# Two-layer graph attention on 8 cores: an own pass for group 6 between two half units, and a quarter of the signs made on GpSimd

### What does this kernel compute?

```python
def gat(h, wh1, wh2, adj, slope):
    e = wh1 + wh2.T                       # 8192 x 8192
    e = where(e > 0, e, slope * e)
    scores = where(adj > 0, e, -huge)
    return softmax(scores, axis=1) @ h

x1 = layernorm(x + relu(gat(x, x @ a0[:64], x @ a0[64:], adj, 0.2)))
h = x1 @ W
x2 = layernorm(x1 + elu(gat(h, h @ a1[:64], h @ a1[64:], adj, 0.01)))
```

### What does the change do?

Group 6 gets an own pass of its own (4 steps) between the two half units of group 7, and the final own pass is left with the 4 steps of group 7. The reordering of early own steps goes; the masks of the two known steps of the final pass are made after the last rows masks. In each of the 32 rows steps of the half units ScalarE makes three signs, and GpSimd makes the fourth: u is compared with -v, and the result (1 or 0) is multiplied by -1. Of the last half unit's parts, VectorE makes two copies and GpSimd one that ScalarE made.

```diff
-OWN_SETS = ((0, 1), (2, 3), (4,), (5,), (6, 7))
-OWN_AFTER = (2, 4, 5, 6)
+OWN_SETS = ((0, 1), (2, 3), (4,), (5,), (6,), (7,))
+OWN_AFTER = (2, 4, 5, 6, 7)
...
-EARLY_OWN = 2
-ORDER = [*range(FINAL - AHEAD), *range(FINAL, FINAL + EARLY_OWN), *range(FINAL - AHEAD, FINAL),
-         *range(FINAL + EARLY_OWN, len(STEPS))]
-PLACE = {t: place for place, t in enumerate(ORDER)}
+KNOWN = HALF // SB
+POOL_SIGNS = [t for t, (_, kind, g, _) in enumerate(STEPS) if kind == "rows" and UNITS[g][2] == HALF]
+SIGNS_AHEAD = 2
...
+            def fourth_signs(first, last):
+                for t in POOL_SIGNS:
+                    if first < t <= last:
+                        _, _, g, s = STEPS[t]
+                        k, block, count = UNITS[g]
+                        pool.wait_ge(masks_used, t - SIGN_SLOTS + 1)
+                        if s == 0:
+                            pool.wait_ge(row_made, 2 * (ROWS_MADE.index(k) + 1))
+                        j = step_blocks(t) - 1
+                        pool.tensor_scalar(rows_view(t, minus_slot(t))[:, j, :],
+                                           u_rows[:, k % U_SLOTS, block * P:(block + count) * P],
+                                           opposite_v[:, s * step_blocks(t) + j:s * step_blocks(t) + j + 1], -1.0,
+                                           ALU.is_lt, ALU.mult)\
+                            .then_inc(fourth_sign, 1)
...
+                    signs_to = last_step_of_batch(n + 1 - ADJ_SLOTS) + SIGNS_AHEAD if n >= BATCHES + ADJ_SLOTS else 0
+                    if n == GROUPS * BATCHES - 1:
+                        signs_to = LAST[-2] - 3
+                    fourth_signs(signs_made, signs_to)
...
-                if t == FINAL + GROUP_STEPS - 1:
+                if t == FINAL + KNOWN:
                     pe.wait_ge(h_copied, h_before(LAST_UNIT))
                     transpose(LAST_UNIT)
...
+                if t in POOL_SIGNS:
+                    blocks = range(wide_by - 1)
                 for j in range(wide_by) if blocks is None else blocks:
...
+                if t in POOL_SIGNS:
+                    dve.wait_ge(fourth_sign, POOL_SIGNS.index(t) + 2)
                 signs = lanes(minus_slot(t))
...
-            for t in range(FINAL, FINAL + EARLY_OWN):
-                make_minus(t)
-                make_plus(t)
-            for t in range(FINAL - AHEAD, FINAL):
+            for t in range(FINAL - AHEAD, FINAL + KNOWN):
                 make_minus(t)
                 make_plus(t)
             u, bs = LAST_UNIT, in_group(LAST_UNIT)
-            make_minus(FINAL + EARLY_OWN)
-            make_plus(FINAL + EARLY_OWN)
             add_parts(u)
             scale(u)
             find_alone(small[:, 5, :], bs)
             mean_if_alone(0, num, small[:, 5, :], bs)
-            make_minus(FINAL + EARLY_OWN + 1)
-            make_plus(FINAL + EARLY_OWN + 1)
             divide(bs)
...
-            make_minus(FINAL + AHEAD)
-            make_plus(FINAL + AHEAD)
             dve.wait_ge(squared, 1)
...
-            make_minus(FINAL + AHEAD + 1)
-            make_plus(FINAL + AHEAD + 1)
             multiply_plus(u)
```

More of the change, by code:

```diff
@@ L227, in build @@
         peak = sb("peak", [P, BLOCKS])
+        opposite_v = peak[:, :]
         columns = sb("columns", [P, 7])
@@ L239, in build @@
         adj_loaded = [sem(f"adj_loaded{i}") for i in range(LOADS)]
-        out_sent = sem("out_sent")
+        out_sent, fourth_sign = sem("out_sent"), sem("fourth_sign")
         own_u_scaled, own_u_spread, own_u_made = sem("own_u_scaled"), sem("own_u_spread"), sem("own_u_made")
@@ L478, in _ @@
                            7: range(15, GROUPS * BATCHES)}
+            signs_made = 0
             for c in range(1, GROUPS):
@@ L498, in _ @@
                     load(n)
+                    if n == OF_UNIT_LOADS[GROUPS - 1]:
+                        pool.wait_ge(row_exp_in, 2)
+                        pool.wait_ge(v_ready, len(X_PARTS))
+                        pool.tensor_scalar(opposite_v, uv[:, :, 1], -1.0, None, ALU.mult).then_inc(fourth_sign, 1)
+                        pool.wait_ge(fourth_sign, 1)
+                    signs_to = last_step_of_batch(n + 1 - ADJ_SLOTS) + SIGNS_AHEAD if n >= BATCHES + ADJ_SLOTS else 0
+                    if n == GROUPS * BATCHES - 1:
+                        signs_to = LAST[-2] - 3
+                    fourth_signs(signs_made, signs_to)
+                    signs_made = max(signs_made, signs_to)
                     if n in MINUS_BEHIND:
                         minus_parts(MINUS_BEHIND[n])
+            fourth_signs(signs_made, LAST[-2])
             blocks, bs = parts_of_unit(LAST_UNIT), in_group(LAST_UNIT)
@@ L513, in _ @@
                 .then_inc(last_minus, 1)
+            pool.wait_ge(last_minus, 1)
+            pool.tensor_copy(minus_1[:, blocks, 0, :], stage[:, 1, bs, :]).then_inc(last_minus, 1)
             pool.wait_ge(last_minus, 2)
@@ L580, in step @@
                     if i == 0:
-                        pe.wait_ge(masks_ready, PLACE[t] + 1)
+                        pe.wait_ge(masks_ready, t + 1)
                     first = STEPS[t][3] * wide_by
@@ L731, in sign @@
                     ins = nc.scalar.activation(rows_view(t, minus_slot(t))[:, j, :], row, ACT.Sign, bias=v)
-                if j == wide_by - 1:
+                if j == wide_by - 1 or t in POOL_SIGNS:
                     ins.then_inc(sign_ready, 1)
@@ L776, in _ @@
             nc.scalar.copy(minus_0[:, of_group(0), 0, :], stage[:, 1, :, :]).then_inc(first_high, 1)
-            for t in ORDER[:FINAL + AHEAD]:
-                n, kind, g, s = STEPS[t]
+            for t, (n, kind, g, s) in enumerate(STEPS[:FINAL + KNOWN]):
                 if t > 0:
@@ L797, in _ @@
                         nc.scalar.activation(fac_1[:, 0:2, :], fac_1[:, 0:2, :], ACT.Exp).then_inc(row_exp_out, 1)
-            for t in range(FINAL + AHEAD, FINAL + AHEAD + HALF // SB):
-                sign(t)
-            bs, plus = in_group(LAST_UNIT), plus_1[:, parts_of_unit(LAST_UNIT), :, :]
+            copy_first(LAST_UNIT)
+            bs = in_group(LAST_UNIT)
             act.wait_ge(rows_ready, LAST_UNIT + 1)
@@ L806, in _ @@
                 .then_inc(xt_copied, 1)
-            t = FINAL + AHEAD + HALF // SB
+            t = FINAL + KNOWN
             sign(t, range(SB // 2))
@@ L810, in _ @@
             sign(t, range(SB // 2, SB))
[L812 to L819, removed]
+            sign(t + 1)
             act.wait_ge(elu_in, 1)
@@ L844, in make_minus @@
                     dve.wait_ge(adj_loaded[load % LOADS], 16 * (load // LOADS + 1))
-                dve.wait_ge(sign_ready, PLACE[t] + 1)
+                dve.wait_ge(sign_ready, t + 1)
+                if t in POOL_SIGNS:
+                    dve.wait_ge(fourth_sign, POOL_SIGNS.index(t) + 2)
                 signs = lanes(minus_slot(t))
@@ L853, in make_plus @@
                     dve.wait_ge(masks_used, t - PLUS_SLOTS + 1)
-                dve.wait_ge(minus_made, PLACE[t] + 1)
+                dve.wait_ge(minus_made, t + 1)
                 tt(lanes(plus_slot(t)), adjacency(t), lanes(minus_slot(t)), ALU.bitwise_xor)\
@@ L1107, in _ @@
                     if minus_done < minus_to:
-                        make_minus(ORDER[minus_done])
+                        make_minus(minus_done)
                         minus_done += 1
                     if plus_done < min(plus_to, minus_done):
-                        make_plus(ORDER[plus_done])
+                        make_plus(plus_done)
                         plus_done += 1
@@ L1238, in _ @@
             exponents_of_unit(u)
-            make_minus(FINAL + AHEAD + 1)
-            make_plus(FINAL + AHEAD + 1)
             multiply_plus(u)
-            t, plus, rest = FINAL + AHEAD + 2, plus_1[:, parts_of_unit(u), :, :], stage[:, 0, bs, :]
-            make_minus(t)
+            t, plus, rest = FINAL + KNOWN, plus_1[:, parts_of_unit(u), :, :], stage[:, 0, bs, :]
+            dve.wait_ge(last_product, 1)
+            nc.vector.tensor_copy(plus[:, :, 0, :], rest).then_inc(last_plus, 1)
             dve.wait_ge(last_plus, 1)
             tt(rest, rest, plus[:, :, 0, :], ALU.subtract).then_inc(last_rest, 1)
+            dve.wait_ge(last_rest, 1)
+            nc.vector.tensor_copy(plus[:, :, 1, :], rest).then_inc(last_plus, 1)
+            make_minus(t)
             make_plus(t)
-            dve.wait_ge(last_rest, 1)
             dve.wait_ge(last_plus, 2)
```

### What did one profiled run look like?

How to read it: one execution, slowest core, us unless ns; L and a number is a source line. 1 busy time by engine, 2 the same in 40 slices (tenths; PEclk the granted TensorE clock), 3 DMA queues, 4 the chain that set the end, 5 groups by cost and what they waited for, 6 DMA issues and landing times.

```text
span 853.0 us, 21810 instructions; the slowest of 8 cores (846.6 to 853.0 us)
## 1 busy us (share of the span) xinstructions
PE 724.7 (85%) x9383; PEld 696.7 (82%) x9383; DVE 632.3 (74%) x1097; ACT 661.0 (77%) x723; POOL 159.1 (19%) x215
## 2 busy tenths in 40 slices
PE   1379899887877889899979879999999978898993
PEld 0279799886877879899969869899998978897992
DVE  4499988647576577976776377885989458999887
ACT  2487799866767779888868768978998876998962
POOL 3476411002011120110210020110202012021011
PEclk9999999999999999999999999999999999999997
DMA  8989999999999999999999999999999999999700
GB/s 144 86 75 76 88 84 87 88 87 88 87 88 87 86 88 86 88 87 88 85 87 87 88 88 86 87 82 88 89 87 88 88 87 88 82 89 88 67 2 12
DMA packets 20543, 70.99 MB, mean 83 GB/s; under 512 B 3552, under 2 KB 3680, under 8 KB 20320
## 3 DMA queue, kind: packets, MB, share of 16 engines
q0 software_dynamic: 18432, 67.12, 93.6%
q1 hardware_dynamic: 1792, 2.43, 0.9%
q10 hardware_dynamic: 224, 0.07, 0.1%
HBM read 270.66 MB, written 0.26 MB: 318 GB/s over the span
## 4 chain that ended last, share of the span: by engine, by line
DMA 37%; PE 31%; DVE 19%; ACT 7%; issue 5%; SPq 1%; POOL 0%; DVEq 0%; POOLq 0%
DMA adj_sb<-adj_t 34%; PE acc L592 29%; ACT minus_sb L731 7%; DVE plus_sb L855 4%; DVE minus_sb L848 3%; DMA w_t_sb<-w_t 3%; DVE stage L910 2%; DVE sum_part L1141 1%; PE acc L636 1%; DVE plus L1031 1%; DVE stage L913 1%; DVE stage L896 1%; DVE w_pair L1127 1%; DVE stage L909 0%; DVE stage L870 0%
## 5 line engine op out<-in xcount | busy, mean ns | idle before, releaser
L731 ACT ACTIVATE minus_sb<-u_rows,uv 128x1024 int8<-128x1024 f32 (+1 forms) x576 | 562.7, 1045 | 96.6 <-PE acc L592 85.7
L592 PE MATMUL acc<-plus,plus_sb 128*128 128x195 bf16 x4480 | 438.1, 251 | 82.9 <-DVE plus_sb L855 79.1
L592 PEld LDWEIGHTS acc<-plus,plus_sb 128*128 128x128 fp8e4 x4480 | 384.8, 98 | 105.2 <-issue 98.6
L592 PE MATMUL acc<-minus,minus_sb 128*128 128x130 f16 x4544 | 314.1, 222 | 0.0
L592 PEld LDWEIGHTS acc<-minus,minus_sb 128*128 128x128 fp8e4 x4544 | 287.5, 98 | 0.5
L848 DVE TENSOR_TENSOR minus_sb<-minus_sb,adj_sb 128x1024 int16<-128x1024 int16 x224 | 162.7, 729 | 130.8 <-DMA adj_sb<-adj_t 123.8
L855 DVE TENSOR_TENSOR plus_sb<-adj_sb,minus_sb 128x1024 int16<-128x1024 int16 x224 | 158.3, 708 | 21.1 <-PE acc L592 20.7
L408 POOL DMA_DIRECT2D adj_sb<-adj_t x112 | 58.1, 522 | 583.1 <-DVE plus_sb L855 564.7
L731 ACT ACTIVATE minus_sb<-u_rows,other_uv 128x1024 int8<-128x1024 f32 x48 | 51.9, 1141 | 11.8 <-PE acc L592 7.6
L848 DVE TENSOR_TENSOR minus_sb<-minus_sb,own_adj 128x1024 int16<-128x1024 int16 x60 | 47.3, 795 | 4.5 <-ACT minus_sb L731 4.4
L855 DVE TENSOR_TENSOR plus_sb<-own_adj,minus_sb 128x1024 int16<-128x1024 int16 x56 | 39.6, 708 | 9.9 <-PE acc L592 9.8
(11 more groups left out here) (176 smaller groups left out, 394.4 us busy)
## 6 DMA issues: line engine op xcount, KB each, us to landing
adj_sb<-adj_t POOLq DMA_DIRECT2D x112, 512.0 KB, 28.7
own_adj<-adj_t POOLq DMA_DIRECT2D x16, 512.0 KB, 16.5
x_sb<-x_rows SPq DMA_DIRECT2D x1, 1024.0 KB, 15.0
x_sb<-x_rows SPq DMA_DIRECT2D x1, 768.0 KB, 9.2
x_sb<-x_rows SPq DMA_DIRECT2D x1, 256.0 KB, 6.0
out<-stage SPq DMA_DIRECT2D x1, 256.0 KB, 2.9
a_row<-a_row ACTq DMA_DIRECT2D x1, 64.0 KB, 7.6
w_ext<-w SPq DMA_DIRECT2D x2, 16.0 KB, 11.4
```

Of the source, the lines that this page charges most:

```text
L592: ins = nc.tensor.matmul(acc[:, bank + b // per_bank, place:place + cols], masks[:, j, column:column + P], parts[:, first + j, :, :].rearr ...
L731: ins = nc.scalar.activation(rows_view(t, minus_slot(t))[:, j, :], row, ACT.Sign, bias=v)
```

### What were the times without the change?

| | before |
|---|---|
| median of 3 runs | 852.32 us |
| the profiled execution | 854.84 us; span of its slowest core 853.0 us |
| busy in the span | TensorE 724.7, VectorE 632.3, ScalarE 661.0, GpSimd 159.1 us |
| DMA engines | full until about 805 us, then idle |
| one Sign of 128x512 on ScalarE, 690 to 806 us | 0.71 us, 121 of them |
| last matmul of the last half unit | ends at 817.95 us |
| VectorE waits from 726 to 820 us | 2.9 us for DMA and 1.1 us for ScalarE, ahead of the minus masks |

### Did it help?

The kernel now needs 2.5% more time.

The changed kernel takes 873.89 us (median of 4 runs, 873.60 to 874.71) beside 852.11 us of the kernel before on the same chip (median of 4 runs). The ratio is 1.0251, with a 95% interval of 1.0231 to 1.0271: 21.8 us more. The direction was forecast, the size was not; the time lies outside the range.

What follows compares the result with a forecast made beforehand. The prediction took the half units as close to bound by VectorE, with TensorE's order behind it, and a VectorE chain as setting the end. It summed 852.3 + 10.5 (later last half unit) - 2.5 (shorter tail) = 860 us, range 850 to 870.

Steps and rivals of the forecast that it cites:

- a last half unit that ends 8 to 13 us later: End of the half units, 818 us before: forecast 8 to 13 us later, entered in the sum as 10.5 us.
- a tail that gives 2.5 us back: Chain behind the last half unit: loses mask pairs of 1.4 us, one whole, others partly hidden; 2.5 us back.
- the stage is close to bound by VectorE, with TensorE's order behind it: Half units, 780 to 801.6 us: VectorE busy 9.45 of 10, then 10.23 of 11.6 us.
- 9.2 us of TensorE for the four steps: Own pass moved ahead of the last half unit's end: four steps of 32 matmuls cost TensorE 9.2 us.
- 4.2 us of TensorE's idle time: TensorE's idle time from 780 to 801.6 us, set against the four own steps; about 5 us stay uncovered.
- about 4 us more for the extra sums: VectorE in the own pass between the half units: extra sums take about 4 us more.
- two steps of masks: VectorE ahead of the last half unit's end: masks of two more steps than before, two times 1.4 us.
- 0.2 to 0.4 us of VectorE each: VectorE's masks slowed beside GpSimd's 32 signs in the half units: 6 to 13 us, a part hidden.
- relieving ScalarE of 23 us: Half units: 32 signs of 0.71 us leave ScalarE, 23 us, but VectorE hardly waits for signs.
- nothing for the clock: Tail: TensorE idles some 7 us before the last two steps, which may cost clock; counted as nothing.
- The strongest way to the other side: GpSimd doesn't delay VectorE, first half unit some 5 us earlier, own pass hidden, shorter chain: 849 us; chance of faster 0.2.

### Why the prediction had the direction and missed the size

The prediction was slower by 8 us, from a last half unit that ends 8 to 13 us later and a tail that gives 2.5 us back. The kernel became slower by 21.8 us, and the last half unit ended 20.0 us later. The main cause is two costs in the half units that nearly add up. The changed kernel with all signs put back on ScalarE, so with the own pass of group 6 between the half units, took 865.22 us: 1.0139 times before, or 11.6 us. The kernel before with nothing but the 32 signs moved to GpSimd took 864.94 us: 1.0137 times before, or 11.4 us.

- That the stage is close to bound by VectorE, with TensorE's order behind it, was right, with ScalarE as full as VectorE. Moving nothing but VectorE's scaling, division and centring of the first half unit into the own pass brought the cost of that pass from 1.0139 to 1.0096 times before. In that run VectorE was busy 11.66 and ScalarE 12.00 of the 12 us from 778 to 790 us.

- The prediction took 9.2 us of TensorE for the four steps, set 4.2 us of TensorE's idle time against them, and let about 5 us stay. The first number was right (9.3 us, 775.89 to 785.22, in the run with all signs on ScalarE), and the subtraction was the first step that failed. TensorE's idle time from 780 to 801.6 us was not free time that earlier work could fill. Most of it is a wait for VectorE's scaling and layer norm of the first half unit, which the program puts into the second half unit's first steps. Steps inserted ahead of that point push the wait along with everything else. With the own pass in, VectorE began that scaling at 788.62 us, 12.4 us after the addition of the parts ended (776.2 us), where it had begun 0.7 us after; from there to the end of the last half unit the time was the same, 41.0 and 41.6 us. Leaving out half of the pass's matmuls (some 4 us) brought about 1 us, as VectorE's sums of the own pass then held TensorE up for 3.40 us. With the scaling inside the pass, 8.3 us stayed from the first half unit's last copy to the second's.

- For VectorE it named about 4 us more for the extra sums, and two steps of masks. The size of the sums was right (3.06 and 1.24 us). But the stated 8 to 13 us have no room for this work: 5 us, 4 us, 2.8 us of masks and 6 to 13 us of signs are 18 to 25 us, and of the signs alone it is said that a part is hidden, not behind what. The sums stood right ahead of the scaling (783.64 to 787.98 us, scaling at 788.62 us). That the unhidden terms come out around the measured 20.0 us is partly luck, as the terms were not the right ones for the signs.

- For the signs it counted 0.2 to 0.4 us of VectorE each, 6 to 13 us, of which a part is hidden. The mechanism was there, and it was about half of the story; that the 11.4 us of the signs lie in this range is luck. In the changed kernel with all signs on ScalarE and the same comparisons made by GpSimd into a buffer that nobody reads, the time was 5 us more than without the comparisons: VectorE's minus masks took 839 ns in place of 729, and no mask waited for a load. The second step that failed is that the wait for GpSimd's own time was put at nothing. A comparison of 512 elements took 2.28 us, while a step takes TensorE 2.3 us, and GpSimd also issues the loads and splits the minus parts. GpSimd's round of one load and two comparisons took 5.3 to 5.5 us, beside 4.62 us of TensorE for the same two steps. So GpSimd set the pace of long stretches of the half units, and VectorE's masks waited for it, up to 2.10 us at a time. Comparisons of half the width, as many and in the same places, brought the cost from 1.0137 down to 1.0036 times before. The trace before had a GpSimd row to start from, 1.07 us for a multiplication of 520 elements; that is less than half of what a comparison took, so it would have given too small a price.

- The Trainium skill's page "GPSIMD Engine Reference", section "Elementwise — side-by-side cycle accounting", gives 769 ns for 512 elements as the best case of a tight loop, and counts data-dependent branching apart. A comparison with a multiplication from f32 to int8 is far from that best case in this trace: 2.28 us for 512 elements, and seven of them from start to end in 15.35 us, or 2.19 us each. The measurement decides.

- That relieving ScalarE of 23 us gives little, as VectorE hardly waits for signs, fits what was measured: no gain from the relief is seen. From 790 to 810 us the relieved ScalarE was busy 10.7 of 20 us, and the first half unit's last copy came at 780.18 us, beside 774.82 before.

- In the tail it counted 2.5 us back, and nothing for the clock. The mask pairs went from between the links, but the tail from the last copy on was 34.5 us, beside 35.0 before. TensorE had nothing to do from 844.6 us on but for the node sum, its granted clock was 0.50 (the 1.2 GHz level) from 848 to 856 us, and the 32 plus matmuls of the last two steps took 5.07 us. With small matmuls in the gap the clock stayed at 1.00, they took 2.91 us, and the ratio fell from 1.0251 to 1.0210. So the 2.5 us were about right, and the clock, named and counted as nothing, took about 2 of them by the traces (3.5 us by the ratios).

- The strongest way to the other side, a comparison that doesn't hold VectorE up and an own pass that disappears in the slack, failed in both of its conditions.

What stays open: how the 11.4 us of the signs alone divide between GpSimd's pace and the stretched masks; both shrink together with the comparison. With the own pass in, the run with the unread comparisons puts 5 us on GpSimd's being busy and 4.6 us on the wait, net of ScalarE's relief. It also stays open which of VectorE, ScalarE and TensorE holds the own pass's last 8.3 us, as VectorE and ScalarE are nearly full there and TensorE is busy 10.23 of 12 us.

### What carries over to other kernels?

Work that is handed to an idle engine has to be timed by that engine's own duration against the period of the loop it joins: an engine with 19% busy time can still become the slowest in the stage, above all when it also issues the loads in program order. Idle time on an engine can be filled by earlier work only if what ends the wait doesn't stand behind that work in some other engine's order; otherwise, as here, the wait moves along. And where a matmul engine is given a gap ahead of the last steps, its clock in those steps belongs in the sum.

### What did the runs show of the hardware that was not expected?

- GpSimd's comparison with a multiplication, f32 to int8, took 2.0 to 3.1 us for 128x512, and at the shortest 1.13 us for 128x256 (two in 2.26 us); multiplying 128x520 of f32 by a factor took 1.07 us on the same engine.
- In the changed kernel, VectorE's masks beside comparisons that ran back to back from 804.68 to 820.03 us took between 0.68 and 1.09 us, 0.69 alone. The Trainium skill's page "SBUF — State Buffer", section "Who interferes with whom", has a VectorE instruction with two SBUF inputs contend with a GpSimd instruction that reads SBUF. The trace agrees in that, and shows a small price: no mask in this stretch was held for the 2.19 us of a comparison, and one at 812.48 us took 0.68 us.
- In the changed kernel TensorE's granted clock was 1.00 from 810 to 846 us (the projection ended at about 844.6 us), 0.59 from 846 to 848 us and 0.50 up to 856 us; the last two steps began at 852.04 us, the clock was 0.85 from 856 to 858 us and 1.00 from there to 860 us.
